# Initial pass of a graph network: the run flags of a tile computed one tile ahead on VectorE

**Trace summary.** How to read it: one execution, slowest core, us unless ns; L and a number is a source line. 1 busy time by engine, 2 the same in 40 slices (tenths; PEclk the granted TensorE clock), 3 DMA queues, 4 the chain that set the end, 5 groups by cost and what they waited for, 6 DMA issues and landing times. The chain is left out here.

```text
span 14887.1 us, 86649 instructions
## 1 busy us (share of the span) xinstructions
PE 2632.1 (18%) x17725; PEld 1921.4 (13%) x17725; DVE 7055.4 (47%) x10087; ACT 4605.4 (31%) x5307; POOL 9921.1 (67%) x10069
## 2 busy tenths in 40 slices
PE   7688888700000000100000100000100000000000
PEld 3366666500000000100000100000100000000000
DVE  8666666677734444444444444444444444311112
ACT  7655555533322222222222222222222222111111
POOL 2277777700177777677777677777677777577776
PEclk9967676655555555555555555555555555555555
DMA  8033333366423333233333233333233332111111
GB/s 311 22 103 104 105 104 104 104 256 252 172 89 95 94 95 94 70 92 95 94 92 95 67 96 94 95 94 92 70 92 96 94 96 91 37 40 42 39 42 37
DMA packets 687000, 1471.85 MB, mean 99 GB/s; under 512 B 312628, under 2 KB 397300, under 8 KB 672228
## 3 DMA queue, kind: packets, MB, share of 16 engines
q1 hardware_dynamic: 275206, 694.30, 13.6%
q0 software_dynamic: 347104, 503.20, 12.9%
q10 hardware_dynamic: 64638, 273.82, 4.6%
HBM read 925.19 MB, written 545.37 MB: 99 GB/s over the span
## 5 line engine op out<-in xcount | busy, mean ns | idle before, releaser
L1417 POOL DMA_INDIRECT arena<-node_rows,di x6272 | 6002.6, 957 | 2026.9 <-issue 1999.4
L1504 DVE SCALAR_TENSOR_TENSOR arena<-ea,arena 128x1120 f32<-128x1120 f32 x224 | 299.3, 1336 | 3960.9 <-DMA arena<-node_rows,di 3960.9
L901 POOL DMA_INDIRECT edge_rows_by_src<-rows_pl,pos_pl x1568 | 1780.6, 1136 | 512.3 <-issue 477.3
L1417 POOL DMA_INDIRECT arena<-source_rows,pair_i x1568 | 1479.5, 944 | 544.4 <-issue 498.9
L1555 DVE TENSOR_TENSOR_SCAN v<-banks,v 128x1421 f32<-128x1421 f32 (+1 forms) x280 | 869.7, 3106 | 1453.2 <-ACT v L1439 1445.5
L1651 PE MATMUL banks<-ident,vc 128*49 128x128 f32 x6 | 2.5, 421 | 8233.9 <-DVE diag L1667 8233.9
L1449 ACT ACTIVATE banks<-d 128x28 f32<-128x28 f32 x224 | 44.3, 198 | 4274.6 <-DVE d L1535 4274.6
L1651 PEld LDWEIGHTS banks<-ident,vc 128*49 128x49 f32 x6 | 0.9, 157 | 8235.6 <-issue 8235.6
L1461 ACT COPY so<-v 128x1372 f32<-128x1372 f32 (+1 forms) x280 | 759.8, 2714 | 181.4 <-DVE v L1555 181.4
L1632 POOL DMA_INDIRECT fx<-state_rows,fix_i x6 | 5.7, 947 | 1158.0 <-POOLq L1568 1052.0
L1510 DVE TENSOR_TENSOR_SCAN banks<-banks,qi 128x1392 f32<-128x1392 f32 x224 | 686.7, 3065 | 7.7
(11 more groups left out here) (354 smaller groups left out, 12301.3 us busy)
## 6 DMA issues: line engine op xcount, KB each, us to landing
state_rows<-so ACTq DMA_DIRECT2D x336, 700.0 KB, 3.2
arena<-fill_rows SPq DMA_DIRECT2D x280, 672.0 KB, 6.1
ea<-edge_attr_by_src SPq DMA_DIRECT2D x224, 560.0 KB, 3.5
arena<-node_rows,di POOLq DMA_INDIRECT x6272
arena<-edge_rows_by_src SPq DMA_DIRECT2D x28, 2408.0 KB, 8.0
er<-edge_rows_by_src SPq DMA_DIRECT2D x28, 2408.0 KB, 8.1
dst_fill_rows<-zeros_cn SPq DMA_DIRECT2D x56, 1134.0 KB
new_d_pl<-dst_fill_rows SPq DMA_DIRECT2D x196, 324.0 KB, 3.2
```

The costliest lines, as they stand in the source:

```text
L901: nc.gpsimd.indirect_dma_start(out=wide, out_offset=bass.IndirectOffsetOnAxis(ap=pos[q][:, j:j + 1], axis=0), in_=rows[q][:, j, :], in_off ...
L1417: nc.gpsimd.indirect_dma_start(out=out, out_offset=None, in_=src, in_offset=bass.IndirectOffsetOnAxis(ap=idx, axis=0)).then_inc(m["g_lande ...
L1504: nc.vector.scalar_tensor_tensor(gh[:, :, 0:RBF], ea[h][:, :, 0:RBF], 0.1, gh[:, :, 0:RBF], ALU.mult, ALU.add).then_inc(m["rows_used"][h], 1)
```

**Old kernel.**

- median of 3 runs: 14916.66 us
- profiled execution: its own time, its span: 14888.96 us, 14887.1 us
- first and last reload of the h = 1 edge rows issued: 2973.8 and 3938.3 us
- VectorE and ScalarE busy in 3600 to 3700 us: 77.01 and 39.99 us
- GpSimd and TensorE busy in 3600 to 3700 us: 0.00 and 0.00 us
- DMA share and rate in 3600 to 3700 us: 0.64, 254 GB/s
- run sums, the second scan (L1364), 56 in all: 3119 ns each
- VectorE weighting and adding of a tile (L1354, L1360): 1558 and 2631 ns
- ScalarE, for each tile: attributes (L1273), spread (L1283), source values (L1287), sums (L1296): 1121, 1353, 1686 and 2726 ns

**Computes.**

```python
gate = silu(edge_attr @ F1W + F1b) @ F2W + F2b
gate = gate + (ei * (ej @ adapt)).sum(-1, keepdims=True)   # ei by source, ej by destination
cw   = where(distances < CUT, 0.5 * (cos(pi * distances / CUT) + 1.0), 0.0)
mj   = node_mult[dst]
msg  = gate * h[dst] * (cw * mj)[:, None]
agg  = segment_sum(msg, src)
tot  = clip(segment_sum(mj, src), 1e-08)
h    = layernorm(h + agg / tot[:, None])
```

**Modification.** In the loop of VectorE the work on a tile is cut into three functions: its flags, its scores, and the rest (weighting and run sums). The flags of the next tile are placed between the scores and the weighting of the present one. The flags of the first tile come ahead of the loop, and the last pair is written out behind it. (The removed lines left out below are the loop shown above.) The operations, their sizes and their buffers are those of before; ScalarE's and SyncE's programs are not touched.

```diff
--- before.py
+++ after.py
@@ -1324,49 +1324,72 @@
                     nc.vector.sem_inc(so_sent[h], 16)
                     nc.vector.sem_inc(ea_sent[h], 32)
                 per = 2 * 8
-                with dve.Fori(0, PAIRS) as i:
-                    c = Chain(dve, chain, i * per)
-                    for h in range(2):
-                        n, k = i + 1, 2 * i + h
...
-                        c.link(nc.vector.tensor_copy(vc[:, :], v[h][:, :, TC]))
+                def flags_of(c, i, h):
+                    k = 2 * i + h
+                    keys = er[h][:, :, C_SRC + 1]
+                    dve.wait_ge(er_in[h], 16 * (i + 1))
+                    nc.vector.tensor_copy(srcf[:, bass.ds(k * TC, TC)], keys)
+                    nc.vector.tensor_copy(logm[:, bass.ds(k * TC, TC)], er[h][:, :, C_MULT])
+                    nc.vector.tensor_copy(k1[h][:, 0:1], kc[:, :])
+                    c.link(nc.vector.tensor_copy(k1[h][:, 1:TC + 1], keys))
+                    nc.vector.tensor_copy(kc[:, :], k1[h][:, TC:TC + 1])
+                    nc.vector.tensor_tensor(flags(k), k1[h][:, 1:TC + 1], k1[h][:, 0:TC], ALU.is_equal
+                                            ).then_inc(flags_ready[h], 1)
+                def scores(c, i, h):
+                    n = i + 1
+                    prod = pf_all[:, h, :].rearrange("p (t f) -> p t f", f=H)
+                    dve.wait_ge(qi_ready[h], n + 1)
+                    c.link(nc.vector.tensor_copy(qi[h][:, 0:GF, 0], qc[:, 0:GF]))
+                    dve.wait_ge(cf_ready[h], n)
+                    c.link(nc.vector.tensor_tensor_scan(flat(qi[h][:, 0:GF, :]), flat(cs_ps[h][:, 0:GF, :]),
+                                                        flat(qi[h][:, 0:GF, :]), 0.0, ALU.mult, ALU.add))
+                    nc.vector.tensor_copy(qc[:, 0:GF], qi[h][:, 0:GF, TC])
+                    c.link(nc.vector.tensor_tensor(
+                        prod[:, :, 0:GF], qi[h][:, 0:GF, 1:TC + 1].rearrange("p f t -> p t f"),
+                        er[h][:, :, C_MULT + 1:C_HC], ALU.mult))
+                    nc.vector.tensor_reduce(sc[h][:, :], prod[:, :, 0:GF], AX, ALU.add).then_inc(sc_ok[h], 1)
+                def sums(c, i, h):
+                    n = i + 1
+                    row = er[h]
+                    prod = pf_all[:, h, :].rearrange("p (t f) -> p t f", f=H)
+                    dve.wait_ge(sc_ok[h], n + 1)
+                    c.link(nc.vector.tensor_tensor(
+                        prod, row[:, :, C_HC:C_G], sc[h][:, :].unsqueeze(2).broadcast_to([P, TC, H]), ALU.mult))
+                    dve.wait_ge(so_ready[h], n)
+                    c.link(nc.vector.tensor_copy(v[h][:, H, 1:TC + 1], row[:, :, C_MULT]))
+                    c.link(nc.vector.tensor_copy(v[h][:, :, 0], vc[:, :]))
+                    nc.vector.tensor_tensor(
+                        v[h][:, 0:H, 1:TC + 1], prod.rearrange("p t f -> p f t"),
+                        row[:, :, C_G:WROW].rearrange("p t f -> p f t"), ALU.add).then_inc(er_used[h], 1)
+                    dve.wait_ge(er_used[h], n + 1)
+                    nc.vector.tensor_tensor_scan(flat(v[h][:, :, :]), flat(cs_ps[h][:, :, :]),
+                                                 flat(v[h][:, :, :]), 0.0, ALU.mult, ALU.add
+                                                 ).then_inc(v_done[h], 1)
+                    dve.wait_ge(v_done[h], n + 1)
+                    c.link(nc.vector.tensor_copy(vc[:, :], v[h][:, :, TC]))
+                flags_of(Chain(dve, chain), 0, 0)
+                with dve.Fori(0, PAIRS - 1) as i:
+                    c = Chain(dve, chain, i * per + 1)
+                    scores(c, i, 0)
+                    flags_of(c, i, 1)
+                    sums(c, i, 0)
+                    scores(c, i, 1)
+                    flags_of(c, i + 1, 0)
+                    sums(c, i, 1)
                     c.last(per)
+                c = Chain(dve, chain, (PAIRS - 1) * per + 1)
+                scores(c, PAIRS - 1, 0)
+                flags_of(c, PAIRS - 1, 1)
+                sums(c, PAIRS - 1, 0)
+                scores(c, PAIRS - 1, 1)
+                sums(c, PAIRS - 1, 1)
 
 
     def edge_pass(kind, run):
```

**After the run.** Faster: a run takes 1.2% less time than it did.

The kernel with the change takes 14725.17 us, the median of 4 runs (14714.18 to 14733.5), against 14912.28 us before (4 runs): a ratio of 0.9878, 95% interval 0.9861 to 0.9895, or 187 us less. The forecast was 14775 us, so it was faster than forecast, inside the range. The profiled execution took 14714.18 us (span 14712.4).

What follows compares the result with a forecast made beforehand. VectorE was taken to set the initial pass's pace, idling 176 us for ScalarE; 176 less about 35 for a later reload gave about 140 us saved: 14775 us, within 14715 and 14840.

Steps and rivals of the forecast that it cites:

- the wait goes off the end in full: VectorE's initial pass: 176.2 us of waiting for ScalarE should vanish, no VectorE work added, the saving coming off the end.
- ScalarE has time enough: Initial pass: some 8 us of VectorE weighting and run sums cover ScalarE's 1.4 and 1.7 us copies.
- the share that the reload would take back: Edge-row reload: landing later, it makes VectorE wait at the flags perhaps 0.5 to 1 us a tile, 30 to 55 us.
- the overlap: Store of the sums, starting about 6 us into the reload: if bandwidth is shared, the load lands one or two microseconds later.
- The prediction's way to a slower kernel: Denser traffic stretches the reload to some 12.6 us, cycle 18.4 us against 17.8: 14950 us; chance of slower 0.03.
- The room that was left: Reload before the flags: 8.1 us load against 8.8 us available on VectorE, about half a microsecond to spare.

**Why the prediction was right about the gain, and wrong about what is given back.**

**The main cause.** Before, VectorE stood idle about 3.1 us in each of 56 tiles of the initial pass, 176.2 us together, while ScalarE spread the tile's flags and copied its source values. With the flags a tile ahead ScalarE does this under VectorE's weighting and sums, and the wait is 4.6 us in all. That is what moved the time from 14912 to 14725 us (ratio 0.9878, interval 0.9861 to 0.9895). With the same code and the flags put back directly ahead of their own scores, the wait was 176.4 us again and the ratio to the kernel before 1.000. The cut loop is no cause.

**Right: the wait goes off the end in full.** The prediction said that VectorE paces the pass, that no work is added to it and that nothing later hides the saving. VectorE's busy share rose from 77 to 95%, a tile takes 14.54 instead of 17.86 us, and the 3.32 us a tile are the 3.1 us of wait and small gaps. By tiles it is 56 x 3.32 = 186 us, the 187 us between the medians.

**Right, with room to spare: ScalarE has time enough.** The prediction counted on some 8 us for the spread, the copy and what stands in front of them. With the flags moved to just before the second scan, which leaves some 3.3 us, the ratio was 0.9871 (0.9854 to 0.9887). What has to be hidden is the 3.1 us behind the flags and no more.

**Wrong: the share that the reload would take back.** The prediction reckoned that the store of the sums, now issued 6 us into the reload of the edge rows, would make it land one or two microseconds later, and took off 30 to 55 us for VectorE's wait at the flags. That term measured 0.3 us. The reload landed 8.1 us after its issue, as before, and the store took the delay itself, 6.6 us instead of 3.1. Without this term the sum would have been 176 us, 14741 us from the median known then (14916.66 us), and not 14775.

**Which part of that step failed.** That VectorE would wait for a later reload was sound: with a second store of 700 KB sent out 0.1 us after the reload, the reload took 10.4 us, VectorE waited 85.9 us at the flags and the ratio to the kernel before rose to 0.9936. What failed was the overlap. A transfer was taken to load the DMA engines from its issue on. But the store of the sums, issued 5.9 us into the reload, moved its first packet only 3.5 to 3.9 us after its issue, and in none of the 28 reloads from 3300 to 3700 us did a packet of a store move while the reload's did. So the store took nothing from the reload. Between the two, the fill rows (672 KB), which SyncE's queue sends behind every reload, had the DMA engines to themselves; that makes up most of the 3.5 us by which the store landed later. Even alone, a store's first packet came 0.84 us after its issue. With the second store sent out 3 us ahead of the reload instead, at most 3 of its 128 packets fell into a reload, which then took 8.3 us. What decides when a queue that stands behind a busy one gets its first turn, no run here shows.

The prediction's way to a slower kernel, a reload of 12.6 us, did not come near: 8.1 us, and 10.4 with 700 KB more beside it.

A store of 700 KB alone, before the change, was issued at 3610.68, moved its packets from 3611.52 to 3613.42 and landed 3.1 us after its issue, so 1.2 us of that moved no bytes. The Trainium skill (DMA: Bandwidth & Descriptors, "Anatomy of one DMA — SWDGE (gpsimd) path") gives each DMA a fixed 2.0 us beside its bytes, for GpSimd's path. For ScalarE's queue the trace agrees in kind, with a smaller number.

Where the second store did meet the reload, 80 packets of the reload and 79 of the store moved in 5 us: one for one, whatever their size (19,264 and 5,600 bytes). As each has 128 packets and the first 32 of the reload went alone, the store ended last, 10.6 us after its issue against the reload's 10.4, though it takes 3.1 us where it is alone. The Trainium skill (DMA: Bandwidth & Descriptors, "Queues, rings and completion order") says that each DMA engine takes turns between its queues by packets. The trace agrees where both queues were moving, and not in the time before the store's first packet, when the other queue alone moved.

**The room that was left.** The prediction saw half a microsecond between the landing of the rows and the flags. The timeline shows 0.05 to 0.8 us: in one tile ScalarE started on the rows at 3613.95 and VectorE on the flags at 3614.74, in the next at 3628.84 and 3628.89. The change works, but next to the edge.

**What to carry to other kernels.**

When an engine waits for another in every tile, and the other waits only for a small result of the first, compute that result for the next tile ahead of the present tile's long operations; what must lie between is the length of the answer, here 3.1 us, and more is not better. Each step earlier makes the loads behind the small result due earlier: with a second store to slow the reload, flags before the weighting lost 86 us to a reload of 10.4 us, and flags before the last scan lost nothing to one of 10.2 us, at the same gain. Count a store against a load only from when its packets move, which a trace shows by queue, and look up which of the two is on the way of the engine that sets the pace.

**What was not expected of the hardware.**

- Of a load and a store in flight together the smaller, later one suffered more: 700 KB issued 0.1 us after 2408 KB landed after 10.6 us, behind the load (10.4 us), though it takes 3.1 us where it is alone. The two queues moved packets one for one (80 and 79 in 5 us), and the store's are the smaller. Issued 5.9 us into the load, a store of that size moved nothing until the load was through: it took 6.6 us, and the load no longer than before.
- DMA engines that are busy 0.97 of the time (361 GB/s) cost the pass nothing as long as no transfer was due earlier than it landed: ratio 0.9868, with the period still set by VectorE.
- ScalarE's queue sends a DMA off while the engine still copies: the extra store went out at 3605.20, ahead of a copy that began at 3606.26 and stood in front of it in the program.
